# Scaled tables kept in memory, result turned inside the last stream, loading and norm merged, scores ahead of the rows, first split made early

**Trace summary.** One profiled execution on the slowest core, in us unless ns is written; L12 is line 12 of the kernel. 1 busy time (PEld: TensorE's weight loads), 2 busy tenths in 40 slices (PEclk: granted clock), 3 DMA queues, 4 the chain that ended last, 5 costly groups with the idle time before them and its releaser, 6 DMA issues.

```text
span 1645.4 us, 46685 instructions
## 1 busy us (share of the span) xinstructions
PE 1447.4 (88%) x19015; PEld 1141.2 (69%) x19015; DVE 1268.2 (77%) x1688; ACT 1290.6 (78%) x1952; POOL 1168.9 (71%) x778
## 2 busy tenths in 40 slices
PE   5998987889999999999987667889999999999986
PEld 3777865767777777777764454767777777777764
DVE  6776657878888888888864857878888888888863
ACT  4876867688888888888875757788888888888874
POOL 3010016888999999999961647888999999999960
PEclk8999998999999999999998878999999999999998
DMA  3100003665656557565640003666566656565542
GB/s 94 52 7 3 0 7 76 129 117 118 118 117 120 115 122 120 114 115 120 117 76 7 1 7 81 134 114 121 115 119 117 119 119 116 114 116 122 111 76 58
DMA packets 350305, 149.09 MB, mean 91 GB/s; under 512 B 298306, under 2 KB 326028, under 8 KB 350092
## 3 DMA queue, kind: packets, MB, share of 16 engines
q1 hardware_dynamic: 350092, 146.11, 45.8%
HBM read 23.10 MB, written 2.10 MB: 15 GB/s over the span
## 4 chain that ended last, share of the span: by engine, by line
PE 33%; POOL 24%; ACT 17%; DVE 11%; issue 8%; DMA 5%; SPq 2%; DVEq 0%; POOLq 0%; ACTq 0%
POOL t L1247 10%; POOL t L1253 7%; PE PS L198 6%; PE PS L200 5%; PE PS L199 5%; DMA t<-t 4%; POOL HL L1271 3%; DVE t L1086 3%; ACT t L969 3%; ACT L1023 2%; ACT L969 2%; POOL HL L1266 2%; PE PS L695 2%; PE PS L399 2%; PE PS L401 2%
## 5 line engine op out<-in xcount | busy, mean ns | idle before, releaser
L1247 POOL TENSOR_TENSOR t<-t 128x1024 f32<-128x1024 f32 x128 | 438.3, 3424 | 100.3 <-DVE t L1086 99.0
L1253 POOL TENSOR_TENSOR t<-t 128x512 f32<-128x512 f32 x256 | 320.8, 1275 | 18.4
L1080 DVE TENSOR_REDUCE t<-t 128x16 f32<-128x1024 f32 x128 | 155.9, 1218 | 97.0 <-ACT t L883 96.9
L198 PE MATMUL PS<-wqh,HH 128*128 128x512 f32 x384 | 171.5, 447 | 34.9 <-DVE t L1086 20.0
L883 ACT ACTIVATE t<-PS 128x1024 f32<-128x1024 f32 x128 | 131.4, 1027 | 74.0 <-PE PS L200 73.7
L1086 DVE SCALAR_TENSOR_TENSOR t<-t,PS 128x1024 f32<-128x1024 f32 x128 | 155.2, 1212 | 20.1 <-ACT t L890 20.1
L1115 DVE TENSOR_REDUCE t<-PS 128x8 bf16<-128x1024 f32 x128 | 156.0, 1219 | 17.9 <-PE PS L669 17.6
L720 PE MATMUL PS<-t 128*64 128x65 f32 x4096 | 147.5, 224 | 23.6 <-DVE t L1146 22.2
L1096 DVE TENSOR_TENSOR t<-t 128x1024 f32<-128x1024 f32 x128 | 163.9, 1281 | 4.4
L896 ACT CAST t<-t 128x1024 bf16<-128x1024 f32 x128 | 133.3, 1041 | 35.9 <-POOL t L1253 33.7
L1103 DVE TENSOR_TENSOR t<-t,PS 128x1024 bf16<-128x1024 f32 x128 | 155.3, 1213 | 6.2 <-ACT PS L903 6.2
(11 more groups left out here) (250 smaller groups left out, 3685.0 us busy)
## 6 DMA issues: line engine op xcount, KB each, us to landing
t<-t SPq DMA_DIRECT2D x254, 130.0 KB, 2.5
t<-in_c_rope SPq DMA_DIRECT2D x128, 128.0 KB, 3.0
t<-yT SPq DMA_DIRECT2D x112, 128.0 KB
t<-t SPq DMA_TRANSPOSE x304, 3.3
t<-in_L_attn_a_x SPq DMA_DIRECT2D x4, 512.0 KB, 7.1
out_x<-t SPq DMA_DIRECT2D x8, 256.0 KB, 3.4
t<-yT SPq DMA_DIRECT2D x16, 127.8 KB
t<-in_L_ffn_wqkv SPq DMA_DIRECT2D x2, 768.0 KB, 4.4
```

Of the source, the lines that this page charges most:

```text
L198: e.matmul(o, ah, bh, start=not more, stop=False, skip_group_check=True)
L1080: e.e.tensor_reduce(ss[:, 0:16], BL.sq, AX.X, ALU.add).then_inc(S.la_ss, 1)
L1247: e.e.tensor_tensor(BL.tc.rearrange("p (x h) d -> p x h d", x=2), BL.qn.rearrange("p (x h) d -> p x h d", x=2), sin.to_broadcast([128, 2, ...
L1253: e.e.tensor_tensor(tv[:, :, 32 * s:32 * s + 32], tv[:, :, 32 * s:32 * s + 32], BL.tc[:, :, 32 * (1 - s):32 * (1 - s) + 32], ALU.add).then ...
```

**Starting point.**

| | before |
|---|---|
| time, median of 3 runs | 1646.56 us (1646.43 to 1647.4) |
| the profiled execution, its own time | 1647.32 us |
| its span | 1645.4 us |
| mean granted clock of TensorE | 0.965 |
| busy PE, ACT, DVE, POOL | 1447.4, 1290.6, 1268.2, 1168.9 us |
| share of the chain that ended last | PE 33%, POOL 24%, ACT 17%, DVE 11%, issue 8%, DMA 5% |

**Computes.**

```python
# x: (2, 2048, 128) float32; _layernorm has no scale or bias
x = x + self_attention(_layernorm(x))     # softmax over axis 1 of x x^T, then times x
x = x + ffn(_layernorm(x))                # two layers (below)
x = x + weighted_values(_layernorm(x))    # weights per token, softmax over tokens, projection
x = x + ffn(_layernorm(x))                # the same two layers again

def _layer(x, wqkv, qs, ksc, wo, lg, lb, w1, b1, w2, b2):
    h = shift_token(x)
    q, k, v = split_heads(h @ wqkv)       # 8 heads of 64
    q = l2norm(q) * qs
    k = l2norm(k) * ksc
    q, k = rotary_xpos(q, k)              # q * cos * scale + rotate_half(q) * sin * scale, ...
    o = local_attention(q, k, v)          # windows of 64, own and previous
    x = x + o @ wo
    h = layernorm(shift_token(x)) * lg + lb
    a, g = jnp.split(h @ w1 + b1, 2, axis=-1)
    return x + (a * gelu(g)) @ w2 + b2
```

**Modification.**

1. In the self-attention SyncE loads the 16 parts of the rotary table once for each layer, POOL multiplies them by the layer's scales, and SyncE stores them in a table `turns` in device memory. The streams load from `turns`, and the scaling in each of their steps is gone.
2. Loading, turning and norm of the input are one stage. PE turns four groups, then norms and turns alternate; the norm uses the banks and buffers of the streams' norm.
3. The self-attention's row transposes come after the first scores of the batch (`rows(b)` at `m == 1`).
4. The first stream's split of chunks 0 to 3 (the first batch) is made during the second batch of the self-attention.
5. The result is turned and copied chunk by chunk in the tail of the last stream, and only the last chunk comes after the last addition; its store is in two halves.

```diff
+        turns = nc.dram_tensor("turns", (128, 2, 4 * DH * NT), F32, kind="Internal").ap()
...
-                    BR = Names(w1=arena(sc, [2, 2 * HID]), w1g=arena(sc, [2, 2 * HID]))
+                    BR = Names(w1=arena(sc, [2, 2 * HID]), w1g=arena(sc, [2, 2 * HID]),
+                               tb=[arena(sc, [4 * DH]) for _ in range(2)])
...
         def load_pe(e):
+            def turn(part):
+                for g in part:
+                    e.wait_ge((S.ld_x0, S.ld_x1, S.ld_x2, S.ld_x3)[g // 2], 16)
+                    e.wait_ge(S.in_x, g - 2 + 1)
+                    for j in range(4):
+                        mm = e.e.transpose(PS[:, g % 2, j * 128:(j + 1) * 128], B0.xtok[:, 4 * g + j, :], ident)
+                    mm.then_inc(S.in_tr, 1)
+
+            def norm(part):
+                layernorm_pe(e, 0, BM, lambda c: split_ready(e, c, 0), part, BESIDE)
+
             e.wait_ge(S.ld_cst, 16)
-            for g in range(8):
-                e.wait_ge((S.ld_x0, S.ld_x1, S.ld_x2, S.ld_x3)[g // 2], 16)
-                for j in range(4):
-                    mm = e.e.transpose(PS[:, g, j * 128:(j + 1) * 128], B0.xtok[:, 4 * g + j, :], ident)
-                mm.then_inc(S.in_tr, 1)
+            turn(range(4))
+            e.wait_ge(S.c_dve, 2)
+            norm(range(1))
+            turn(range(4, 6))
+            norm(range(1, 2))
+            turn(range(6, 8))
+            norm(range(2, NCH + 2))
             pe_end(e)
+
+        def load_act(e):
+            def norm(part):
+                layernorm_act(e, 0, BM, part, BESIDE)
+
+            def plain(c):
+                e.wait_ge(S.in_x, c + 1)
+                plain_act(e, x1, 0, (c,))
+
+            plain(0)
+            plain(2)
+            e.wait_ge(S.c_dve, 2)
+            norm(range(1))
+            plain(4)
+            norm(range(1, 2))
+            plain(6)
+            norm(range(2, NCH + 2))
+            act_end(e)
+
+        def load_pool(e):
+            plain_pool(e, x1, 0)
+            for c in range(NCH):
+                e.wait_ge(S.ln_hi, c + 1)
+                e.e.tensor_tensor(chunk(HL, c), chunk(yT, c), chunk(HH, c).bitcast(F32), ALU.subtract).then_inc(S.ln_lo, 1)
+            pool_end(e)
 
         def load_dve(e):
...
+            def masks():
+                for x in range(2):
+                    e.e.tensor_copy(mk[:, x, :].rearrange("p (c k) -> p c k", k=128),
+                                    B0.mkf[:, 128 * x:128 * x + 128].rearrange("p (o k) -> p o k", o=1).to_broadcast([128, 4, 128]))
+                e.e.tensor_copy(eye[:, :].rearrange("p (c k) -> p c k", k=64),
+                                B0.mkf[:, 256:320].rearrange("p (o k) -> p o k", o=1).to_broadcast([128, 8, 64]))
+
+            e.e.memset(cstv[:, 3:4], 1e-36).then_inc(S.c_dve, 1)
+            e.e.tensor_copy(cenr[:, :], cen).then_inc(S.c_dve, 1)
+
+            def turned_x(part):
+                for g in part:
+                    e.wait_ge(S.in_tr, g + 1)
+                    e.e.tensor_copy(chunk(x1, g), PS[:, g % 2, :]).then_inc(S.in_x, 1)
+
+            def plain(c):
+                e.wait_ge(S.in_x, c + 1)
+                plain_dve(e, x1, 0, (c,))
+
+            def norm(part):
+                layernorm_dve(e, 0, BM, part, BESIDE, True)
+
+            turned_x(range(2))
+            plain(1)
+            turned_x(range(2, 4))
+            plain(3)
+            turned_x(range(4, 8))
+            plain(5)
             e.wait_ge(S.ld_mk, 16)
-            for x in range(2):
-                e.e.tensor_copy(mk[:, x, :].rearrange("p (c k) -> p c k", k=128),
-                                B0.mkf[:, 128 * x:128 * x + 128].rearrange("p (o k) -> p o k", o=1).to_broadcast([128, 4, 128]))
-            e.e.tensor_copy(eye[:, :].rearrange("p (c k) -> p c k", k=64),
-                            B0.mkf[:, 256:320].rearrange("p (o k) -> p o k", o=1).to_broadcast([128, 8, 64]))
+            masks()
+            norm(range(1))
+            plain(7)
+            norm(range(1, NCH))
             dve_end(e)
 
...
@@ -353,29 +415,61 @@
 
         def self_attention_sp(e, stage):
             others_ended(e, stage)
+
+            def load_turn(p):
+
+                e.wait_ge(S.tr_st, 16 * (p - 2 + 1))
+                e.wait_ge(S.tr_ld, 16 * p)
+                t = p % NT
+                e.e.dma_start(BR.tb[p % 2], a["c_rope"][:, 4 * DH * t:4 * DH * (t + 1)]).then_inc(S.tr_ld, 16)
+
+            def store_turn(p):
+                l, t = divmod(p, NT)
+                e.wait_ge(S.tr_sc, p + 1)
+                e.wait_ge(S.tr_st, 16 * p)
+                e.e.dma_start(turns[:, l, 4 * DH * t:4 * DH * (t + 1)], BR.tb[p % 2]).then_inc(S.tr_st, 16)
+
+            def layer_turns(l):
+
+                for p in range(NT * l, NT * l + NT):
+                    load_turn(p)
+                    if p > NT * l:
+                        store_turn(p - 1)
+                store_turn(NT * l + NT - 1)
+
             for l in range(2):
                 e.wait_ge(S.w_lo, l)
                 e.e.dma_start(BS.stage, a["L0_ffn_wqkv"][l]).then_inc(S.ld_attw, 16)
                 e.e.dma_start(wo[:, l, :, :], a["L0_ffn_wo"][l].rearrange("(c p) d -> p c d", p=128)).then_inc(S.ld_attw, 16)
+                if l == 0:
+                    layer_turns(0)
                 e.wait_ge(S.ld_attw, 32 * (l + 1))
             e.wait_ge(S.w_lo, 2)
             for l in range(2):
                 for i in range(3):
                     e.e.dma_start(raw_w2(l)[0:CW[i], i, :], a["L0_ffn_w2"][l, C0[i]:C0[i] + CW[i], :]).then_inc(S.ld_w2, 16)
+            layer_turns(1)
+            e.wait_ge(S.tr_st, 16 * 2 * NT)
 
         def raw_w2(l):
             return BS.stage[:, 384 * l:384 * l + 384].rearrange("p (i d) -> p i d", d=D)
 
         def self_attention_pe(e, stage):
             others_ended(e, stage)
-            for b in range(NB):
+
+            def rows(b):
+
                 for g in range(4):
                     e.wait_ge(S.sa_out, 4 * b)
                     for j in range(4):
                         t = 4 * g + j
                         mm = e.e.transpose(PS[:, 4 + g, j * 128:(j + 1) * 128], yT[:, b, t * 128:(t + 1) * 128], ident)
                     mm.then_inc(S.sa_tr, 1)
+
+            for b in range(NB):
                 for m in range(NT + 2):
+                    if m == 1:
+                        rows(b)
...
@@ -418,6 +512,9 @@
                     e.wait_ge(S.sa_ex, i + 1)
                     e.wait_ge(S.sa_pv, t - 3 + 1)
                     e.e.copy(BS.Eh[m % 3][:, h * 1024:(h + 1) * 1024], BS.E[h]).then_inc(S.sa_hi, 1)
+                if t == NT + 8:
+                    e.wait_ge(S.sa_out, 4)
+                    plain_act(e, x1, 1, (0, 2))
                 if t in (4, 12):
                     l = t // 8
...
@@ -437,6 +534,8 @@
                     e.e.tensor_copy(BS.ntok[:, 4 * g:4 * g + 4, :].rearrange("p a b -> p (a b)"),
                                     PS[:, 4 + g, :]).then_inc(S.sa_tok, 1)
                 for m in range(NT):
+                    if b == 1 and m == 10:
+                        plain_dve(e, x1, 1, (1, 3))
                     t, q = NT * b + m, m % 3
...
@@ -466,6 +565,16 @@
 
         def self_attention_pool(e, stage):
             others_ended(e, stage)
+
+            def scale_turns(l):
+                for p in range(NT * l, NT * l + NT):
+                    tb = BR.tb[p % 2].rearrange("p (c x) -> p c x", c=2)
+                    e.wait_ge(S.tr_ld, 16 * (p + 1))
+                    e.e.tensor_tensor(tb, tb, qks[:, l, :, :].rearrange("p a b -> p (a b)")[:, None, :]
+                                      .to_broadcast([128, 2, 2 * DH]), ALU.mult).then_inc(S.tr_sc, 1)
+
+            e.wait_ge(S.ld_small, 16 * (len(small) + 2))
+            scale_turns(0)
             for l in range(2):
                 e.wait_ge(S.w_hi, l + 1)
...
                 e.wait_ge(S.w_2h, l + 1)
                 e.e.tensor_tensor(w2l[:, l, 0:2, :], raw_w2(l)[0:114, 0:2, :], w2h[:, l, 0:2, :].bitcast(F32), ALU.subtract)
...
 
...
@@ -555,11 +666,11 @@
                 shifted(BL.ysf, C, S.ys_f)
 
             def tables(i):
-                t = i % NT
+                l, t = tile(i)[0], i % NT
                 if i >= 4:
                     e.wait_ge(S.la_rp, 2 * hi(i - 4) + 2)
                 e.wait_ge(S.tb_ld, 16 * hi(i))
-                e.e.dma_start(BL.tb[i % 4], a["c_rope"][:, 4 * DH * t:4 * DH * (t + 1)]).then_inc(S.tb_ld, 16)
+                e.e.dma_start(BL.tb[i % 4], turns[:, l, 4 * DH * t:4 * DH * (t + 1)]).then_inc(S.tb_ld, 16)
 
             def own(i):
...
@@ -605,6 +716,17 @@
                     shift_for_feed_forward(chunk_at(s, 7))
                 if 0 <= s - 2 < TS:
                     past(s - 2)
+            if u == 1:
+                od = out.rearrange("b (t p) d -> p (b t) d", p=128)
+                for g, (sem, n) in enumerate(((S.ou_ca, 1), (S.ou_ca, 2), (S.ou_cp, 1), (S.ou_cp, 2), (S.ou_ca, 3),
```

(149 more changed lines are left out.)

8 lines of the change are left out of this document (2 added, 6 removed).

**After the run.** Run time went down by 1.6%.

| | before | changed |
|---|---|---|
| time, median | 1646.98 us (1646.43 to 1651.26, 4 runs) | 1621.27 us (1620.5 to 1621.8, 4 runs) |
| ratio of the two, 95% interval | | 0.9838 (0.9821 to 0.9855) |
| span of the profiled execution | 1645.4 us | 1619.3 us |
| busy PE, ACT, DVE, POOL | 1447.4, 1290.6, 1268.2, 1168.9 us | 1445.1, 1289.2, 1266.2, 1116.8 us |

A forecast was written before the change was run, and what follows sets the result against it. The prediction took the streams as bound by a chain through POOL, DVE, ACT and transposing DMA, PE close behind, and the beginning by a chain of stages; 15 + 8 + 5 + 2 + 4 = 34 us gave 1613 us, range 1598 to 1629.

The forecast's parts named there:

- The streams: POOL's scalings bound them: In the two long streams, taking POOL's table scaling off the chain of waits was counted as 15 us.
- The bound of 22 us: Most that removing scaling could shorten the streams' chain: 32 periods of four tiles x 0.69 us.
- named PE as the neighbour: In the streams PE was close behind POOL's chain, busy 150.55 of 160 us, with little room below it.
- Making the tables is free while a part takes under 4 us: Beside the self-attention, 32 loads, scalings and stores of table parts stay off the path below about 4 us each.
- Loading and norm merged, 8 us: At the beginning, the 1.64 us handover goes and the norm starts while later chunks arrive: 8 us.
- The rows behind the scores, 5 us for two batches: In the self-attention, 16 transposes (3.65 us) move behind the first scores; the second batch also hides adding the result: 5 us.
- The early split, 2 us: At the first stream's head, splitting the first four chunks early takes off about 2 us.
- The end, 4 us: At the end, 32 transposes (3.70 us) become a few for the last chunk, copy and store behind: 4 us.
- The strongest way to slower: A table part takes about 7 us, second-layer weights come some 45 us late, ScalarE waits: about 1658 us; slower had chance 0.05.

**Why the prediction of 1613 us was right in its direction and 8 us too low.**

The kernel became faster by 26 us, forecast were 34 us with a range that held the measured time. **The main cause of the gain is the beginning**: with the merged loading and norm, the reordered rows and the early split alone the kernel before became 13 us faster (ratio 0.9921, 0.9902 to 0.9941). The tables alone brought 7 us (0.9958, 0.9942 to 0.9974), and putting the result back in its own stage in the changed kernel cost 5.4 us (ratios 0.9871 and 0.9838, each within 0.002). The three add up to 25 of 26 us, with some 6 us of uncertainty, and give no sign that the parts help or hinder one another. Of the 34 us that the prediction added up, two terms were too large, 15 us for the streams and 8 us for the merged start, and two too small, 2 us and 4 us for the early split and the end; that the sum missed by 8 us and not by more is in part luck. By the terms of the sum:

1. *The streams: POOL's scalings bound them, 15 us to be had of at most 22.* This term was the step that failed. From the first to the last of ScalarE's squares, streams with scaling took 573.8 to 578.8 us, 576.4 on average over five kernels; without it 569.3 to 573.0 us, 571.9 on average over four kernels: 4.5 us for each stream, 9 us for both (the kernel with no scaling anywhere, at 579.2 and 568.9 us, is left out; with it the gain is 4.1 us for each). The bound of 22 us was reckoned from two periods of the pattern; over the whole chain of waits of the kernel before, the scaling has 16.0 us. And it says nothing of the chain behind the one that it shortens. In the two streams POOL had 201 and 174 us of the chain before and 68 and 74 us in the changed kernel; ScalarE rose from 107 and 100 to 179 and 169 us and DVE from 56 and 53 to 86 and 75 us, while PE had 132 and 141 and then 137 and 130 us. The prediction named PE as the neighbour; what took POOL's place was ScalarE and, with less, DVE. ScalarE's two loads of function tables, 1.28 us each, had been on the chain of the kernel before already, in each pattern of four tiles:

```profile
619.57 1.28 ACT L969
...
622.56 1.28 ACT L1023
```

   When these loads, 72 us of the changed kernel's chain, were left out as well (and a square computed in place of the Gelu), another 19 us came off by the ratios, 22.5 us by the medians, 16 us of it in the streams, and then 57% of the chain was PE's. That relief of DVE or PE would have brought as much is not ruled out. The page "ScalarE: Activation LUTs" of the Trainium skill, section "What ACT_TABLE_LOAD costs", gives about 1283 ns for such a load, whichever the set; the trace agrees, with 1283 ns in the mean over 26 of them between 300 and 800 us.

2. *Making the tables is free while a part takes under 4 us.* A part took about 2.6 us, and no engine waited for the tables, yet the first batch was 1.9 us longer in the profiles with the making (103.8 us in the mean of five, 101.9 of six). The greater part of it, 1.2 us, is a lower granted clock, 0.958 against 0.969; whether the making brings that about is open. The other 0.7 us can be what POOL and DVE cost one another, which is not shown by a run of its own. That they stood in each other's way is shown: a scaling that took 0.73 us took 1.74 beside DVE's work, and DVE's addition of 128x1 elements 0.70 us instead of 0.15:

```profile
131.55 1.74 POOL L573 TENSOR_TENSOR t<-t,qks 128x256 f32<-128x256 f32 x1 [2.36 <-DMA t<-in_c_rope]
...
132.60 0.70 DVE L548 TENSOR_TENSOR t<-t 128x1 f32<-128x1 f32 x1
```

   Both kernels show it at its plainest where POOL splits a layer's weights, in one operation of 3.53 us; DVE's small scaling, elsewhere 0.29 us, then takes 3.50 (3.52 us beside 3.53 in the kernel before):

```profile
112.71 3.53 POOL L580 TENSOR_TENSOR wql<-t,wqh 128x1536 fp32r<-128x1536 f32 x1 [24.09 <-ACT wqh L521]
112.82 3.50 DVE L554 TENSOR_SCALAR t<-t 128x128 f32<-128x128 f32 x1
```

   The page "SBUF — State Buffer" of the Trainium skill, section "Who interferes with whom", says that the two share a pair of ports as an exclusive lock: whoever comes first has it for the whole instruction. The pair of lines agrees, 3.50 beside 3.53 us.

3. *Loading and norm merged, 8 us.* The prediction counted a handover of 1.64 us and the overlap of the norm with the arrival of the later chunks. Measured was half: the norm's last product came 2.8 us earlier in this pair of profiles, 3.9 to 4.7 us in six others with the merged stage (33.3 to 33.6 us, against 37.5 to 38.0). From 20 to 34 us TensorE's granted clock was 0.88 to 1.00 in those six and 0.76 in the changed kernel's profile. With the stage put back apart the kernel took 2.5 us more, with overlapping intervals. But the input had landed by 12 us in both kernels, and the last of it was turned and copied at 16.9 us in the merged stage, against 13.3 us before: the first half of the merged stage is a chain of DVE's own copies, splits and masks, one behind another, and merging takes nothing off it. The norm's later products wait for them, here TensorE for the sixth chunk (chain of waits of the changed kernel):

```profile
17.98 1.75 DVE mk L274 x2
19.73 0.34 DVE eye L276
20.06 0.61 DVE yT L370
20.69 0.43 DVE HH L373
21.12 0.34 DVE HH L318
21.49 1.63 DVE HL L320
23.12 0.61 DVE yT L370
23.87 0.77 PE PS L338
```

4. *The rows behind the scores, 5 us for two batches.* The size was right, its place was not: the second batch became 4.9 us shorter, 92.2 to 93.0 us in seven kernels against 97.2 to 97.8 in four, as ScalarE waits 6.9 us instead of 13.2 for its first scores. The first gained about 0.6 us, less than the profiles vary by, as the 2.5 us of copies of the rows then stand ahead of DVE's first low half. With this order alone undone in the kernel that has only the parts of the beginning, the time rose from 1633.66 to 1642.15 us; undone in the changed kernel, it stayed at 1621.03 us. In the profiles the first square of the first stream came 4.5 us later in the one and 3.6 us later in the other; the rest of both differences lies behind it, in code that the order doesn't touch. So what they agree on is the gain ahead of the streams.

5. *The early split, 2 us.* From the self-attention's last addition to the first square 17.7 or 17.8 us passed without it and 13.5 to 15.3 us with it: about 3 us.

6. *The end, 4 us.* Too small: 6.9 us in the profiles, 5.4 us by the ratios. The prediction subtracted the transposes and left standing what was queued behind them. From the start of the last addition to the end it was 11.6 us and is 4.7. Besides the transposes (3.70 us, now 1.11 for the last chunk) the copies and the issue of eight stores went off the path, of which two halves are left:

```profile
1616.11 0.37 ACT L1136 COPY t<-PS 128x256 f32<-128x256 f32 x1 [3.29 <-PE PS L938]
1616.50 0.37 SPq L726 DMA_DIRECT2D out_x<-t  x1
1616.53 0.42 DVE L1378 COPY t<-PS 128x256 f32<-128x256 f32 x1 [1.19 <-PE PS L938]
1616.99 0.40 SPq L728 DMA_DIRECT2D out_x<-t  x1
```

The strongest way to slower was that a part of the tables takes about 7 us and the second layer's weights come late. It did not occur, as a part took 2.6 us: ScalarE split them at 111.16 us, at its thirteenth tile as before, and POOL had stood idle for 24.09 us by then.

**What to carry to other kernels.**

A link's share of the chain bounds what it is worth, and the next chain decides how much of that is paid: 16 us of scaling on the chain (95 us of POOL's time) bought about 9 us of the streams, and 72 us of table loads on it (81 us of ScalarE's time) about 20 us of the kernel, and then PE was in the way. So with four engines busy for 84 to 95% of a stage, a half and a quarter of such a bound were paid. Add up a link over the whole chain, and not from two periods. Handovers, and what merely stands ahead of a stage's first product or behind its last, paid nearly in full, 18 us of the 19 counted: 18 of 26 us came from the two ends of the program, the seam between two batches and the head of a stream. Before merging two stages, look which engine's own work fills the first one; merging shortens nothing that is one engine's chain.

**What the runs showed of the hardware.**

- An instruction of POOL blocked one of DVE until it ended: 3.50 us for an operation of 0.29 us, beside one of 3.53 us. Another of POOL stretched DVE's operation of 0.15 us to 0.70 us; both ended at 133.3 us.
- TensorE's clock fell to 1.2 GHz for some microseconds in other places in each execution. In the changed kernel and in the one with only the result apart PE stands idle for 1.8 us in the first batch, where DVE was held up beside POOL's split of weights. Then the granted clock was 0.72 in the mean from 119 to 125 us in the changed kernel, with PE busy for 6.00 of 6 us, while in the other it was 1.00 from 110 to 125 us. With the same instructions up to that point, the second batch of the self-attention ended at 232.1 us in one profile and at 228.1 us in the other.
- A load of a function table took 1.28 us of ScalarE and no more: the chain shows 0.01 to 0.02 us of waiting ahead of each of the two loads at 645.09 and 648.08 us, and behind them.
